# ScalarE draws the first layer's selection matrices, the attribute sums are spread over three counting stages, and normalized rows are made inside the edge loop

**Profile.** How to read it: one execution, slowest core, us unless ns; L and a number is a source line. 1 busy time by engine, 2 the same in 40 slices (tenths; PEclk the granted TensorE clock), 3 DMA queues, 4 the chain that set the end, 5 groups by cost and what they waited for, 6 DMA issues and landing times. The chain is left out here.

```text
span 11723.7 us, 160666 instructions
## 1 busy us (share of the span) xinstructions
PE 7143.8 (61%) x37883; PEld 5195.9 (44%) x37884; DVE 6649.6 (57%) x17683; ACT 2564.6 (22%) x6113; POOL 7320.0 (62%) x7076
## 2 busy tenths in 40 slices
PE   2235266666688324863555388887874777665495
PEld 1112144444444223632333266665763555454385
DVE  9763178878888540142444488886224777733503
ACT  0002011111233122120000233333122444411222
POOL 0777777777688767767777677774333777243421
PEclk9667688888899757986777578777987888788598
DMA  5101166666544204532333111111653333345254
GB/s 169 38 11 53 37 199 205 204 205 203 162 134 135 78 4 148 171 125 63 102 102 101 21 9 9 9 9 6 194 181 121 104 103 104 94 150 150 71 181 141
DMA packets 854949, 1262.66 MB, mean 108 GB/s; under 512 B 215211, under 2 KB 633045, under 8 KB 853612
## 3 DMA queue, kind: packets, MB, share of 16 engines
q1 hardware_dynamic: 549564, 701.59, 19.1%
q0 software_dynamic: 304816, 554.88, 18.6%
HBM read 972.24 MB, written 290.25 MB: 108 GB/s over the span
## 5 line engine op out<-in xcount | busy, mean ns | idle before, releaser
L3133 POOL DMA_INDIRECT gat_edges_rows<-gat_table,gat_src x1080 | 1087.1, 1007 | 329.6 <-issue 322.9
L1839 DVE TENSOR_TENSOR l_acc<-l_acc,l_sum_o 128x260 f32 (+1 forms) x1664 | 702.5, 422 | 680.0 <-PE l_sum_o L1756 568.4
L1342 POOL DMA_INDIRECT l_sum_rows<-l_feats,l_sum_ix x832 | 816.4, 981 | 264.1 <-issue 220.1
L1342 POOL DMA_INDIRECT l_max_rows<-pairs,l_max_ix x832 | 815.3, 980 | 257.1 <-issue 232.1
L1756 PE MATMUL l_sum_o<-l_sum_rows,l_sum_s 128*128 128x256 f32 x1664 | 617.0, 536 | 582.8 <-DMA l_sum_rows<-l_feats,l_sum_ix 546.9
L1488 PE MATMUL l_max_qe<-l_acc,l_max_st 128*128 x1664 | 542.5, 482 | 606.1 <-DVE l_max_prod L1543 605.7
L3300 DVE TENSOR_REDUCE gat_edges_top<-gat_edges_mx 128x4 f32<-128x512 f32 x1080 | 734.5, 684 | 66.9 <-PE gat_edges_mx L3204 63.4
L1756 PEld LDWEIGHTS l_sum_o<-l_sum_rows,l_sum_s 128*128 128x128 f32 x1664 | 422.9, 266 | 777.1 <-issue 586.8
L2846 POOL DMA_INDIRECT m_by_node<-m_ffn_ys,m_homes x280 | 283.4, 1012 | 672.1 <-DVE m_ffn_ys L2923 606.6
L1488 PEld LDWEIGHTS l_max_qe<-l_acc,l_max_st 128*128 128x128 f32 x1664 | 375.3, 237 | 701.4 <-issue 640.9
L256 POOL DMA_INDIRECT back_records<-l_sum_carried x368 | 558.2, 1517 | 161.3 <-issue 111.8
(11 more groups left out here) (767 smaller groups left out, 19388.3 us busy)
## 6 DMA issues: line engine op xcount, KB each, us to landing
along<-l_max_rows SPq DMA_DIRECT2D x208, 512.0 KB, 4.2
l_sum_rows<-along SPq DMA_DIRECT2D x208, 512.0 KB, 3.5
m_ffn_w1b<-in_L_ffn_W SPq DMA_DIRECT2D x108, 512.0 KB, 3.7
m_ffn_w2b<-in_L_ffn_W SPq DMA_DIRECT2D x108, 512.0 KB, 3.8
m_ffn_w1b<-in_L_ffn_w SPq DMA_DIRECT2D x32, 1024.0 KB, 5.0
m_ffn_w2b<-in_L_ffn_w SPq DMA_DIRECT2D x32, 1024.0 KB
l_proj_taken<-m_by_node SPq DMA_DIRECT2D x42, 768.0 KB, 7.3
m_ffn_b2b<-in_L_ffn_b SPq DMA_DIRECT2D x196, 128.0 KB, 3.6
```

The source lines that it names most:

```text
L1342: pool.indirect_dma_start(rows[:, j, :], None, table, bass.IndirectOffsetOnAxis(ap=ix[:, j:j + 1], axis=0)).then_inc(sem, 16)
L1839: dve.tensor_tensor(a, a, o[:, j, 0:R].unsqueeze(1), ALU.add).then_inc(acc_own, 1)
L3133: pool.indirect_dma_start(rows[:, q % RR, j, :], None, table, bass.IndirectOffsetOnAxis(ap=L.src[:, t:t + 1], axis=0)).then_inc(got[q % GS ...
```

**Timings so far.**

| what | value |
|---|---|
| measured time, median of 3 (lowest to highest) | 11714.87 us (11709.42 to 11715.41) |
| the profiled execution: its time, its span | 11725.46 us, 11723.7 us |
| busy of the span: PE, DVE, ACT, POOL | 61%, 57%, 22%, 62% |
| counting phases, start of the last DVE instruction: main, back, gat | 291.1, 490.9, 774.9 us |
| `edge_max` gathers (POOL, 832 indirect transfers) | 1453.0 to 3074.3 us, mean 980 ns, idle before them 257.1 us in all |
| of `edge_max`, 1600 to 3000 us: busy in 200 us of DVE, ACT, POOL | about 163, 38, 153 us |
| ACT 128x512 bf16 activation in `edge_max` (`l_max_far`) | 724 ns |
| DVE draws one 128x512 selection matrix | 684 ns |
| `edge_sum` ends, next phase begins on DVE | 4053.8 us |

**Task.**

```python
# first graph layer: softmax attention over the incoming edges of each node
q, k, v = [(h @ W + b).reshape(N, 4, 64) for W, b in ((Wq, bq), (Wk, bk), (Wv, bv))]
score = einsum('ehc,ehc->eh', q[dst], k[src]) / 8
m  = segment_max(score, dst, N)                    # edge_max in the kernel
ex = exp(score - m[dst])
agg = segment_sum(ex / segment_sum(ex, dst, N)[dst] * v[src], dst, N)   # edge_sum

# third graph layer: its edge scores use 64 attributes for each edge
e = leaky_relu(concat(z[src], z[dst], edge_attr_64) @ W_att.T)   # edge_attr_64: (100000, 64)

# second mixture: a small graph attention (131072 edges) makes the router's scores,
# and the experts then work on the same normalized rows
z = layernorm(x)
scores = gat(z)                                    # gat_edges in the kernel
out = sum_over_top2(g[e] * (gelu(z @ W1[e] + b1[e]) @ W2[e] + b2[e]))
```

**Modification.** Three parts. First, in `edge_max` and `edge_sum` of the first layer the selection matrix is no longer one comparison on DVE: ACT takes |target - column| for each of the 4 tiles of a quad, then relu(1 - that) once over the quad, which is 1 where they are equal and 0 elsewhere. Second, the attribute sums leave the first counting phase in part: chunks 0 to 6 of 34 stay in `main`, 7 to 15 go to `back`, 16 to 33 to `gat`; the features `x` are now loaded in `gat`, since the attribute buffers use that room. Third, `gat_norm` is gone: ACT makes the normalized rows, one tile in every second step of `gat_edges`, and SP stores them as they come; `make_lists` stores nothing any more.

```diff
@@ AttributeSums (new) @@
+    def fetch(self, sp, beside=None):
+        sp.dma_start(self.w[:], self.watt_d[0:1, 2 * D:2 * D + 64].to_broadcast([P, 64])).then_inc(self.w_in, 16)
+        for k, q in enumerate(range(*self.chunks)):
+            if k >= self.AB:
+                sp.wait_ge(self.scored, k - self.AB + 1)
...
+    def send(self, sp):
+        lo, hi = self.quads
+        sp.wait_ge(self.joined, 1)
+        sp.dma_start(self.L.unmoved[:, lo * 5 * Q:hi * 5 * Q], self.out[:, lo:hi, :].rearrange("p c k -> p (c k)")
+                     ).then_inc(self.sent, 16)
+        sp.wait_ge(self.sent, 16)
+    def add(self, dve, part):
+        first, last = self.chunks
+        upto = first + part * (last - first) // T
+        for q in range(self.added, upto):
...
+            dve.tensor_tensor(a, a, bc(self.w[:], 1, [P, self.AC, 64]), ALU.mult).then_inc(self.weighed, 1)
+            dve.wait_ge(self.weighed, k + 1)
+            dve.tensor_reduce(self.ew[:, q * self.AC:(q + 1) * self.AC], a, AX.X, ALU.add).then_inc(self.scored, 1)
@@ count_edges @@
-                        if attr_d is not None:
-                            add_share(k * 22 // T)
+                        sums_of.add(dve, k if mine else k // 2)
...
+                if x_d is not None:
+                    dve.wait_ge(sums_of.joined, 1)
+                    dve.memset(core.x[:, T - 1, :], 0.0).then_inc(x_zeroed, 1)
@@ edge_max (edge_sum has the same, with its own waits) @@
+                def draw(q, slot):
+                    wait_free(act, far_ready, q - 7, q)
+                    if dot:
+                        wait_free(act, st_turned, q - 7, q)
+                    for j in range(Q):
+                        ins = act.activation(s4[:, slot, j, :], core.row[:], ACT.Abs,
+                                             bias=L.dst[:, ds(q * Q + j, 1)], scale=-1.0)
+                    ins.then_inc(apart, 1)
+                    act.wait_ge(apart, q + 1)
+                    act.activation(s4[:, slot], s4[:, slot], ACT.Relu, bias=core.ones[:, 0:1],
+                                   scale=-1.0).then_inc(s_ready, 1)
...
-                steps(act, n, [(0, index)] + [(1, copy_st)] * dot + [(3, exclude), (5, copy_pt)], unroll=S8, lead=16)
+                steps(act, n, [(0, draw)] * drawn + [(0, index)] + [(1, copy_st)] * dot + [(3, exclude), (5, copy_pt)], unroll=S8, lead=16)
...
-                steps(dve, n, [(0, onehot), (3, score), (4, split), (7, update)], lead=16,
+                steps(dve, n, [(0, onehot)] * (not drawn) + [(3, score), (4, split), (7, update)], lead=16,
@@ gat_edges @@
+                for t in range(T):
+                    sp.wait_ge(z_made, t + 1)
+                    sp.dma_start(rows_of(z_rows, t), z[:, t % 2, :]).then_inc(z_kept[t % 2], 16)
...
+                def normal(q, slot):
+                    if q % 2 == 0 and q // 2 < T:
+                        t = q // 2
+                        if t >= 2:
+                            act.wait_ge(z_kept[t % 2], 16 * (t // 2))
+                        act.activation(z[:, t % 2, :], core.x[:, t, :], ACT.Identity, bias=core.nmean[:, t:t + 1],
+                                       scale=core.rstd[:, t:t + 1]).then_inc(z_made, 1)
@@ layer1_ffn @@
-    with nc.sbuf_tensor("gat_z", [P, T, D], F32) as z:
-        normalize(nc, core, z, "gat_norm", add=False, measure=False)
@@ gnn_stack_kernel @@
+            count_edges(nc, core, main, a["src"], a["dst"], (sums, (0, 7), (0, 40)),
+                        clear=core.sorted_rows)
+            count_edges(nc, core, back, a["dst"], a["src"], (sums, (7, 16), (40, 90)), beside=unmoved.take(40))
+            count_edges(nc, core, gat, ei[0], ei[1], (sums, (16, 34), (90, main.columns)), beside=unmoved.take(50),
+                        x_d=a["x"])
```

More of the change, by code:

```diff
@@ L325, in _, with __init__, open, join @@
                     dve.tensor_copy(L.extra[:], recf[:, :, 2])
-def count_edges(nc, core, L, src_d, dst_d, attr_d=None, watt_d=None, beside=None, clear=None, x_d=None):
+class AttributeSums:
+    AC, AB = 23, 3
+    def __init__(self, nc, ctx, core, L, attr_d, watt_d):
+        C = L.cols
+        full = L.edges // C
+        even = full - full % 16
+        self.L, self.full, self.watt_d = L, full, watt_d
+        self.shares = [(lo, hi) for lo, hi in ((0, even), (even, full)) if hi > lo]
+        self.tail = attr_d[L.edges - C:L.edges, :].rearrange("(o c) k -> o c k", o=1)
+        self.attr = attr_d[0:full * C, :].rearrange("(p c) k -> p c k", c=C)
+        assert C % self.AC == 0
+        W = -(-C // Q) * Q
+        self.ew = ctx.enter_context(nc.sbuf_tensor("attr_sums", [P, W], F32))
+        room = core.x[:].rearrange("p t d -> p (t d)")
+        a, b = self.AB * self.AC * 64, L.quads * 5 * Q
+        self.at = room[:, 0:a].rearrange("p (b c k) -> p b c k", b=self.AB, c=self.AC)
+        self.out = room[:, a:a + b].rearrange("p (c k) -> p c k", k=5 * Q).bitcast(I32)
+        self.out_f = room[:, a:a + b].rearrange("p (c k) -> p c k", k=5 * Q)
+    def open(self, ph, chunks, quads):
+        self.chunks, self.quads = chunks, quads
+        self.w = ph.sb("attr_w", [P, 64])
+        self.w_in, self.weighed, self.scored, self.joined, self.sent = [ph.sem(k) for k in (
+            "attr_w_in", "weighed", "scored", "joined", "attr_sent")]
+        self.landed = [ph.sem(f"attr{k}") for k in range(self.AB)]
+        self.added = chunks[0]
+        return self
+    def fetch(self, sp, beside=None):
[3 more added lines that the diff above has]
+                sp.wait_ge(self.scored, k - self.AB + 1)
+            cols = slice(q * self.AC, (q + 1) * self.AC)
+            for lo, hi in self.shares:
+                sp.dma_start(self.at[lo:hi, k % self.AB], self.attr[lo:hi, cols, :]).then_inc(self.landed[k % self.AB], 16)
+            sp.dma_start(self.at[self.full:self.full + 1, k % self.AB], self.tail[:, cols, :]
+                         ).then_inc(self.landed[k % self.AB], 16)
+    def send(self, sp):
[8 more added lines that the diff above has]
+        for q in range(self.added, upto):
+            k = q - first
+            if k == 0:
+                dve.wait_ge(self.w_in, 16)
+            a = self.at[:, k % self.AB]
+            dve.wait_ge(self.landed[k % self.AB], 16 * (len(self.shares) + 1) * (k // self.AB + 1))
+            dve.tensor_tensor(a, a, bc(self.w[:], 1, [P, self.AC, 64]), ALU.mult).then_inc(self.weighed, 1)
+            dve.wait_ge(self.weighed, k + 1)
+            dve.tensor_reduce(self.ew[:, q * self.AC:(q + 1) * self.AC], a, AX.X, ALU.add).then_inc(self.scored, 1)
+        self.added = max(self.added, upto)
+    def join(self, dve):
+        lo, hi = self.quads
+        first, last = self.chunks
+        assert self.added == last
+        dve.wait_ge(self.scored, last - first)
+        field = self.out_f[:, lo:hi, 0:4 * Q].rearrange("p c (j k) -> p c j k", k=4)[:, :, :, 2]
+        dve.tensor_copy(field, self.ew[:, lo * Q:hi * Q].rearrange("p (c j) -> p c j", j=Q)).then_inc(self.joined, 1)
@@ L333, in count_edges @@
+def count_edges(nc, core, L, src_d, dst_d, sums_part, beside=None, clear=None, x_d=None):
     C, K, TE = L.cols, L.chunk, L.tiles
@@ L349, in count_edges @@
         rl = ph.sb("rl", [P, W])
-        ew = ph.sb("ew", [P, W]) if attr_d is not None else None
-        out = ph.sb("out", [P, L.quads, 5 * Q], I32)
+        sums_of = sums_part[0].open(ph, *sums_part[1:])
+        mine = sums_of.L is L
+        out = sums_of.out if mine else ph.sb("out", [P, L.quads, 5 * Q], I32)
         rec = out[:, 0:cq, 0:4 * Q].rearrange("p c (j k) -> p c j k", k=4)
-        recf = out[:].bitcast(F32)[:, 0:cq, 0:4 * Q].rearrange("p c (j k) -> p c j k", k=4)
+        recf = (sums_of.out_f if mine else out[:].bitcast(F32))[:, 0:cq, 0:4 * Q].rearrange("p c (j k) -> p c j k", k=4)
         quads = lambda ap: ap.rearrange("p (c j) -> p c j", j=Q)
@@ L386, in count_edges @@
                                 "nothing", "written", "attr_in")]
[L387 to L390, removed]
-        if attr_d is not None:
[L392 to L399, removed]
+        hot, grouped, looked, summed = [ph.sem(n) for n in ("hot", "grouped", "looked", "summed")]
+        x_zeroed, x_in = ph.sem("x_zeroed"), ph.sem("x_in")
         nblk = -(-TE // 512)
@@ L416, in _ @@
                     carrier.fetch(sp)
[L417 to L432, removed]
+                sums_of.fetch(sp)
+                if not mine:
+                    sums_of.send(sp)
+                if x_d is not None:
+                    sp.dma_start(core.x[:, 0:T - 1, :], x_d[0:(T - 1) * P, :].rearrange("(t p) d -> p t d", p=P)
+                                 ).then_inc(x_in, 16)
+                    sp.wait_ge(x_zeroed, 1)
+                    sp.dma_start(core.x[0:LAST, T - 1, :], x_d[(T - 1) * P:N, :]).then_inc(x_in, 16)
                 sp.wait_ge(filled, 1)
@@ L442, in _ @@
                 sp.wait_ge(tot, 4)
```

(83 more changed lines are left out.)

**Outcome.** Run time went down by 2.2%.

| what | before | after |
|---|---|---|
| measured time, median (lowest to highest), 8 runs each | 11715.14 us (11707.17 to 11723.64) | 11458.68 us (11454.82 to 11470.57) |
| ratio to before, 95% interval | | 0.9783 (0.9772 to 0.9793) |
| the profiled execution's span | 11723.7 us | 11444.1 us |

A forecast was written before the change was run, and what follows sets the result against it. The prediction priced each part by the engine ending its phase (DVE in `main`, POOL's records in `back`, `gat` and `edge_sum`): -57 - 50 + 0 - 24 = -131, so 11585 us, range 11500 to 11680.

The forecast's parts named there:

- The term of `edge_sum`: First layer's `edge_sum`: POOL's record transfers are no longer slowed by the drawing on DVE; 50 us less, at most 106.
- the loop hardly shortens: `edge_sum` loop: bound by DVE at 3.57 us a quad, it goes over to ACT and gains almost nothing.
- ACT's 3.8 us a quad: `edge_sum`: ACT's time from 1.32 us a quad plus 2.3 to 2.5 us for five new activations.
- at most the tail's 106 us: `edge_sum`: upper limit of its gain, the time by which POOL's records end after the loop.
- a guess of half the tail: `edge_sum`: 50 us less expected from POOL's transfers, 1.5 us each in the loop and 0.96 in the tail of 106 us.
- `edge_max` was forecast at 0: First layer's `edge_max`: freed DVE gives a little, late drawing takes a little; about 0, at worst 80 us more.
- POOL's pace of 1.26 us a transfer: `edge_max`: POOL issues six transfers a quad at about 1.26 us and sets 7.6 us.
- The fear that the chain through ACT would become the bound: `edge_max`: chain PE, ACT (copies, draw), PE about 7 us, just under POOL's 7.6; if ACT's stream bound it, +190 us.
- Counting: Counting phases: `main` loses 91 us, 27 chunks moved to `back` and `gat` cost 35 us; net 55 to 60 less.
- The rows made in the edge loop: `gat_norm` gone: 49 rows at 0.59 us and a phase's ends, 27 us less, 3 back in `gat_edges`; net 24.
- the 3 us expected back: `gat_edges`: making the rows there, where ACT has room, costs 3 us of the 27 us gained.
- The way to a slower kernel: Both edge loops bound by ACT's in-order stream: `edge_max` +190 us, `edge_sum` +40, 11860 us in all; slower 0.04.

**Why the prediction was wrong in size.**

It forecast 131 us less (11585 us, 11500 to 11680). The kernel became 256 us faster, 11458.68 us: the right way, but outside the range. **The main cause of the outcome is `edge_sum` of the first layer: moving the drawing of its selection matrices from VectorE to ScalarE, alone, made the kernel 150 us faster (11563.76 against 11713.5 us).** Of the 150 us, 107 are the tail of GpSimd's record transfers behind the loop, which vanished because VectorE's comparison no longer holds them up, and 43 are the loop, 826 us before and 783 after.

- **The term of `edge_sum` was mis-sized: 50 us forecast, 150 measured.** Its mechanism was right: the phase ended 106 us behind its loop with POOL's records, and the comparison slowed these. The first fault was to hold that the loop hardly shortens. The forecast set ACT's 3.8 us a quad against DVE's busy 3.57 us, but the loop itself took 826/208 = 3.97 us a quad. It came down to 783/208 = 3.76 us. That this lies near the forecast 3.8 us is luck, for ACT is not busy that long: it reached 667/208 = 3.2 us, since the four activations of a quad overlap and take 1.27 us together, not four times 0.39. The bound "at most the tail's 106 us" fell with it, since the loop gave 43 us of its own. Most of that is VectorE's time: with a reduction of 0.68 us a quad put back in the comparison's place the loop took 816 us. What sets the 3.76 us now was not tried; PE is the busiest, with 685 us.
- **The second fault was to price the release of the transfers by a guess of half the tail, when the trace before the change let one count it.** A transfer issued during a DVE operation with two SBUF inputs waits for its end and then takes 0.83 us, unless it is issued within 0.04 us of the operation's start. Before, comparison and multiplication took turns at this and tied POOL to two transfers in each period of 3.84 us; 379 of 536 transfers were held. Without the comparison 105 were, another 97 fell on the very start of the multiplication and ran free, and the mean went from 1.42 to 1.10 us. With the comparison computed on VectorE once more, into a tile that nobody reads, the changed kernel lost 147 us, and the tail was back (100 us). With a reduction of the same 0.68 us in its place it lost 34 us, had no tail, and the 157 transfers issued during a reduction took 0.96 us. By the Trainium skill, page "SBUF — State Buffer", section "Who interferes with whom", two SBUF inputs on DVE contend with a GpSimd instruction that reads SBUF and a reduction does not: these two runs agree, 1.38 against 0.96 us.
- **`edge_max` was forecast at 0 and gave 38 us.** The step that failed is that POOL's pace of 1.26 us a transfer was taken as fixed. The stage is set by POOL, and the same release took its gathers from a mean of 980 to 952 ns and its moved records from 1000 to 973 ns: 35 us in 1248 transfers. Before the change 147 of them were issued while VectorE compared and took 1.17 us on average, the others 0.96; that is 30 of the 35 us. The fear that the chain through ACT would become the bound did not come true: after the change PE waited for the drawn matrix 185 times, 276 us in all between 1500 and 2900 us, but POOL waited little for what ACT gives it, as the waits of that stretch show (us in total, times, longest):

```profile
PE l_max_stp L1537 <- ACT l_max_s L1518: 275.9, 185, 1.7
...
POOL l_max_rows L1385 <- ACT l_max_ix L1496: 22.2, 73, 0.3
```

- **Counting was forecast at 57 us less and gave 50, by two errors that nearly cancel.** `main` lost 75 us, not 91: with no chunk of attribute sums left between the operations of its second loop (12 before), DVE waited for PE there, 16.7 us instead of 0.4. In `back` and `gat` the moved 27 chunks cost 13 + 12 us, not 35. This part was read from the two traces and not run alone.
- **The rows made in the edge loop were forecast at 24 us less.** The separate pass gone gave 25.5 us, and `gat_edges` with 49 more activations of 0.61 us got no longer (1493.6 against 1500.7 us, `gat_self` included): the 3 us expected back did not come. Also read from the traces alone.
- **The way to a slower kernel, ScalarE's in-order stream as the bound of both loops, did not occur:** ACT was busy 667 of 791 us in `edge_sum` and 692 of 1610 us in `edge_max`.

With the drawing moved in `edge_max` alone the kernel was 61 us faster, 23 more than the stage gave; in the profiled execution the unchanged `edge_sum` was 31 us shorter, because fewer transfers were held (353 instead of 379) and some were issued later within the multiplication. The time of `edge_sum` with the comparison in it therefore differed by 31 us between two kernels in which it is the same code, by a rhythm whose origin is open.

**What to carry to other kernels.**

When GpSimd issues indirect transfers beside VectorE work, look at the timeline of both and sort the transfers by the VectorE operation that runs at their issue: an operation with two SBUF inputs costs them up to nearly its own length, a reduction does not, and one issued just as the operation starts costs only that operation, up to 0.07 us; so VectorE's busy time alone doesn't price it. When a phase ends with one engine's tail, price both the tail and the loop, since taking an operation from the loop can shorten both. A gain in an engine that paces a stage counts for every instruction of it, even where its mean falls by only 28 ns.

**What the runs showed of the hardware.**

- Whether a transfer is held depends on where in the operation it is issued. In the six traces of `edge_sum`, 1350 transfers were issued between 0.05 us after the start and 0.15 us before the end of an operation with two SBUF inputs (comparison or multiplication). All ended 0.83 to 0.85 us after that operation. Another 228 were issued between 0.03 us before and 0.05 us after its start. All but one of them took 0.95 to 1.00 us, and the operation became longer instead: 1.23 to 1.30 us for the multiplication of 1.22, 0.70 to 0.75 for the comparison of 0.68.
- A `TENSOR_TENSOR` with one input in SBUF and one in PSUM held none of 154 transfers, a reduction none of 157.
- Two engines can fall into step. With two such operations a period, a held transfer's end (0.83 us after the operation's) and the 0.30 us to the next issue met the other operation each time: 379 of the 452 transfers in the loop were held, though these operations fill only (0.68 + 1.22)/3.84 = 49% of it.
- Four 128x128 activations in a row took 1.27 us, 0.32 us each, where their mean duration is 0.39 us.
